# k's rest channels as row pairs in 64x64 tiles on TensorE, q's on VectorE, and the scores in 24 blocks of 32 rows

### Which function is being tuned?

```python
def conv(x, qkv_w, dw_w, proj_w, temperature):     # x is (2, 192, 256, 256), 8 heads of 24 channels
    qkv = einsum('oc,bchw->bohw', qkv_w, x)         # 192 -> 576 channels
    qkv = depthwise 3x3 convolution of qkv with dw_w, padding SAME
    q, k, v = split(qkv, 3, axis=1)
    # to (b, 8, 192, 256*256/8): a head is 24 channels times 8 chunks of 32 image rows
    q, k, v = (t.reshape(b, HEADS, c, -1) for t in (q, k, v))
    q, k = l2norm(q), l2norm(k)
    attn = softmax(einsum('bhcn,bhdn->bhcd', q, k) * temperature)
    out = einsum('bhcd,bhdn->bhcn', attn, v).reshape(b, c, h, w)
    return einsum('oc,bchw->bohw', proj_w, out)
result = x + conv(group_norm(x, 32 groups))         # all in float32
```

### Which lines change?

Roles of the two rest tiles are exchanged. `q_rest` becomes two slots of 256 pixels on 128 partitions, with seven taps on VectorE. `k_rest` becomes eight slots; its 128 partitions hold two groups of 32 channels, each with an even and an odd image row, and its taps are products in four 64x64 tiles of the array. The scores are made in 24 blocks of 32 rows of q, four of them side by side on 128 PSUM partitions. Softmax then works on 6 blocks of 128 partitions and not on 8 of 96.

```diff
-TILES = {"k0": (8, C, None), "q0": (4, 0, None), "k_rest": (4, C + P, CHUNK_HALVES), "q_rest": (4, P, ROW_PAIRS),
+TILES = {"k0": (8, C, None), "q0": (4, 0, None), "q_rest": (2, P, OWN_HALVES), "k_rest": (8, C + P, ROW_PAIRS),
...
-DVE_TILES = ["k0", "q0", "k_rest"]
+DVE_TILES = ["k0", "q0", "q_rest"]
...
+                        elif halves == OWN_HALVES:
+                            parts = [(bank[REST * half:REST * (half + 1), 0:W], col, REST, 2 * half + j, 1, g) for half in range(2)]
                         elif halves == ROW_PAIRS:
-                            parts = [(bank[REST * half:REST * (half + 1)], REST, s, g - 1 + half) for half in range(2)]
+                            parts = [(bank[QUAD * n:QUAD * (n + 1)], col + QUAD * (n // 2), QUAD, s, 2, g - 1 + n % 2) for n in range(4)]
...
+            def convolve_pairs(r, e):
...
+                for group in range(2):
+                    free_small(("pair", r, e, group))
                 for n in range(6):
                     ahead, dx = n // 3, n % 3
-                    mm = pe.matmul(small_bank(f), pair_diag[:, ahead, dx, :],
-                                   u["q_rest"][:, (r // 2 + ahead) % U_RING["q_rest"], 2 * j:2 * j + 2, dx:dx + W], start=n == 0, stop=n == 5)
-                mm.then_inc(small_ready, 1)
+                    for group in range(2):
+                        rows = slice(REST * group, REST * (group + 1))
+                        for half in range(2):
+                            s = 4 * e + 2 * half
+                            mm = pe.matmul(small_bank(("pair", r, e, group))[REST * half:REST * (half + 1)],
+                                           pair_diag[rows, ahead, dx, :],
+                                           u["k_rest"][rows, (r // 2 + ahead) % U_RING["k_rest"], s:s + 2, dx:dx + W],
+                                           start=n == 0, stop=n == 5)
+                        if n == 5:
+                            mm.then_inc(small_ready, 1)
...
             def make_scores(r):
-                for h in range(HEADS):
-                    heads = slice(HC * h, HC * (h + 1))
+                for i in range(ROW_BLOCKS):
                     for half in range(2):
-                        mm = pe.matmul(psum[0:LQ, 4 + h // 2, LK * (h % 2):LK * (h % 2 + 1)],
-                                       q_t[:, r % 2, half, heads, :].rearrange("p c s -> p (c s)"),
-                                       k_t[:, half, heads, :].rearrange("p c s -> p (c s)"),
-                                       start=r == 0 and half == 0 and h % 2 == 0, stop=r == ROWS1 - 1 and half == 1,
-                                       skip_group_check=True)
+                        for quad in range(4):
+                            n = 4 * i + quad
+                            h, c0 = n // 3, 8 * n
+                            to = psum[BLOCK * quad:BLOCK * (quad + 1), 4 + i // 2]
+                            k_parts = []
+                            if h <= V0_HEADS:
+                                k_parts += [k0_t[:, half, HC * h:min(HC * (h + 1), P), :]]
+                            if h >= V0_HEADS:
+                                k_parts += [k_rest_t[r % 2][:, half, max(HC * h - P, 0):HC * (h + 1) - P, :]]
+                            at = LK * (i % 2)
+                            for part, k_part in enumerate(k_parts):
+                                wide = k_part.shape[1] * CHUNKS
+                                mm = pe.matmul(to[:, at:at + wide],
                                               q_t[:, r % 2, half, c0:c0 + 8, :].rearrange("p c s -> p (c s)"),
                                               k_part.rearrange("p c s -> p (c s)"),
                                               start=r == 0 and half == 0 and i % 2 == 0 and part == 0,
                                               stop=r == ROWS1 - 1 and half == 1, skip_group_check=True)
+                                at += wide
...
             def by_pixels(r, fills):
                 first_conv(groups[1])
+                if r % 2 == 0:
+                    convolve_pairs(r, 1)
                 to_pixels("k0", r, (2, 3))
                 first_conv(groups[2])
                 to_pixels("q0", r, (0, 1))
+                if r % 2 == 0:
+                    pairs_to_pixels(r, 0)
                 first_conv(groups[3])
-                to_pixels("k_rest", r, (0, 1))
+                rest_to_pixels(r)
+                if r % 2 == 0:
+                    pairs_to_pixels(r, 1)
                 first_conv(groups[4])
-                if r % 2 == 0:
-                    convolve_row_pair(r, 1)
-                    to_pixels("q_rest", r, (0, 1))
                 make_scores(r)
...
+            def take_pair_pixels(r, e):
+                for half in range(2):
+                    f = ("k_rest", r, e, half)
+                    act.wait_ge(small_ready, small_index[f] + 1)
+                    for q in range(2):
+                        ins = act.activation(k_rest_t[q][:, half, :, 4 * e:4 * (e + 1)],
+                                             small_bank(f)[:, 256 * q:256 * (q + 1)].rearrange("p (s c) -> p c s", s=OWN), ACT.Identity)
+                    ins.then_inc(small_evac, 1)
+
+            def take_pairs(r, e):
...
+                for group in range(2):
+                    f = ("pair", r, e, group)
+                    act.wait_ge(small_ready, small_index[f] + 1)
+                    s = 4 * e + 2 * group
+                    act.activation(conv["k_rest"][0][:, s:s + 2, :], small_bank(f).rearrange("p (s w) -> p s w", s=2),
+                                   ACT.Identity).then_inc(small_evac, 1)
```

More of the change, by code:

```diff
@@ L37 @@
 LP = LK // 2
+ROW_BLOCKS = HEADS * LQ // P
+BLOCK = 32
 V0_HEADS = P // HC
@@ L52 @@
 LAST = len(TAPS) - 1
-CHUNK_HALVES, ROW_PAIRS = "own chunks, others", "even rows, odd rows"
-TILES = {"k0": (8, C, None), "q0": (4, 0, None), "k_rest": (4, C + P, CHUNK_HALVES), "q_rest": (4, P, ROW_PAIRS),
+CHUNK_HALVES, OWN_HALVES, ROW_PAIRS = "own chunks, others", "own chunks 0 and 1, 2 and 3", "32 channels of two rows"
+TILES = {"k0": (8, C, None), "q0": (4, 0, None), "q_rest": (2, P, OWN_HALVES), "k_rest": (8, C + P, ROW_PAIRS),
          "v0": (8, 2 * C, None), "v_rest": (4, 2 * C + P, CHUNK_HALVES)}
@@ L74, in tap_count @@
     return (len(TAPS) - FIRST_ON_DVE[m]) * r + k - FIRST_ON_DVE[m] + 1
-DVE_TILES = ["k0", "q0", "k_rest"]
-U_RING = {"k0": 4, "q0": 4, "k_rest": 4, "q_rest": 2}
+DVE_TILES = ["k0", "q0", "q_rest"]
+PIXEL_BANKS = {"k0": 4, "q0": 2, "q_rest": 1}
+U_RING = {"k0": 4, "q0": 4, "q_rest": 4, "k_rest": 2}
 def u_schedule():
     def fills(g):
-        tiles = STAGE2 if g >= SETS1 else ["q_rest"] + DVE_TILES if g % 2 else DVE_TILES
-        return [(g, m, j) for m in tiles for j in range(SLOTS[m] // 2)]
+        tiles = STAGE2 if g >= SETS1 else DVE_TILES + ["k_rest"] if g % 2 else DVE_TILES
+        return [(g, m, j) for m in tiles for j in range(FILLS[m])]
     first1 = fills(0) + fills(1) + fills(2)
@@ L105, in small_fill_schedule @@
     for r in range(ROWS1 + 1):
[L106 to L109, removed]
+        if r % 2:
+            order += [("k0", r - 1, 0), ("k0", r - 1, 1), ("pair", r - 1, 1, 0), ("pair", r - 1, 1, 1)]
+            order += [("k0", r - 1, 2), ("k0", r - 1, 3), ("q0", r - 1, 0), ("q0", r - 1, 1)]
+            order += [("k_rest", r - 1, 0, 0), ("k_rest", r - 1, 0, 1), ("q_rest", r - 1, 0)]
+            order += [("k_rest", r - 1, 1, 0), ("k_rest", r - 1, 1, 1)]
+        elif r:
+            order += [(m, r - 1, j) for m in DVE_TILES for j in range(PIXEL_BANKS[m])]
         if r < ROWS1:
             if r % 2 == 0:
-                order += [("row_pair", r, 0)]
+                order += [("pair", r, 0, 0), ("pair", r, 0, 1)]
             if r == 2:
@@ L145, in u_count @@
     def u_count(g, tile):
-        return u_index[g, tile, SLOTS[tile] // 2 - 1] + 1
+        return u_index[g, tile, FILLS[tile] - 1] + 1
     def set_count(g):
-        return max(n for f, n in u_index.items() if f[0] == g or f[:2] == (g + 1, "q_rest")) + 1
+        return max(n for f, n in u_index.items() if f[0] == g or f[:2] == (g + 1, "k_rest")) + 1
     def first_set(tile):
@@ L201, in conv_preact_core @@
         second_mem = sb("second_mem", [P, 8, W])
-        junk = [ao_main, ao_rest]
+        junk_more = sb("junk_more", [P, 2, W])
+        junk_spare = logits_mem[:, 4 * W:6 * W].rearrange("p (s w) -> p s w", w=W)
+        junk = [ao_rest[:, s] for s in range(4)] + [junk_more[:, s] for s in range(2)] + [junk_spare[:, s] for s in range(2)]
         u_start = {m: PAD * sum(U_RING[n] * SLOTS[n] for n in STAGE1[:i]) for i, m in enumerate(STAGE1)}
@@ L278, in conv_preact_core @@
         CONSTS, LATE_CONSTS = 6, 5
-        squares = [(m, r) for r in range(ROWS1) for m in STAGE1 if m != "q_rest" or r % 2 == 0]
+        squares = []
+        for r in range(ROWS1):
+            if r % 2 == 0:
+                squares += [("k0", r), ("q0", r), ("q_rest", r), ("set0", r)]
+            else:
```

(135 more changed lines are left out.)

175 lines of the change are left out of this document (80 added, 95 removed).

### What does the profiler show before the change?

One profiled execution on the slowest core, in us unless ns is written; L12 is line 12 of the kernel. 1 busy time (PEld: TensorE's weight loads), 2 busy tenths in 40 slices (PEclk: granted clock), 3 DMA queues, 4 the chain that ended last, 5 costly groups with the idle time before them and its releaser, 6 DMA issues.

```text
span 1866.3 us, 16328 instructions; the slowest of 8 cores (1816.1 to 1866.3 us)
## 1 busy us (share of the span) xinstructions
PE 1500.8 (80%) x5602; PEld 735.2 (39%) x5602; DVE 1627.9 (87%) x1175; ACT 1024.8 (55%) x2281; POOL 132.4 (7%) x145
## 2 busy tenths in 40 slices
PE   0003688899999998999998899998995888979887
PEld 0002235445445444544544445544351433323332
DVE  5785498998898898898999998899969999999970
ACT  0001558777677677667777777677454333433421
POOL 0000100000000000000000000000000001110111
PEclk9999899988887888888999987898786898999987
DMA  9996564454364363364373463373336899999998
GB/s 311 338 344 176 135 135 104 91 121 108 74 136 100 74 143 80 79 148 90 82 155 85 93 139 81 80 156 79 94 103 154 222 270 268 296 287 290 285 255 207
DMA packets 174178, 301.84 MB, mean 162 GB/s; under 512 B 9840, under 2 KB 150960, under 8 KB 164880
## 3 DMA queue, kind: packets, MB, share of 16 engines
q1 hardware_dynamic: 131904, 196.72, 38.5%
q0 software_dynamic: 26064, 78.91, 22.6%
q10 hardware_dynamic: 16128, 25.17, 4.2%
HBM read 183.32 MB, written 50.34 MB: 125 GB/s over the span
## 4 chain that ended last, share of the span: by engine, by line
PE 43%; DVE 20%; ACT 18%; DMA 12%; issue 7%; SPq 0%; POOL 0%; ACTq 0%; DVEq 0%; POOLq 0%
DVE conv_mem L1007 17%; PE psum L473 13%; PE psum L496 10%; PE psum L526 8%; PE psum L478 7%; DMA u_mem<-x_k 6%; ACT ao_main L717 5%; ACT u_mem L673 4%; DMA result<-second_mem 4%; PE psum L518 3%; ACT qk_mem L696 2%; ACT second_mem L742 2%; ACT ao_rest L717 2%; DVE qk_mem L926 2%; ACT result L730 1%
## 5 line engine op out<-in xcount | busy, mean ns | idle before, releaser
L1007 DVE SCALAR_TENSOR_TENSOR conv_mem<-u_mem,taps,conv_mem 128x1024 f32<-128x1024 f32 (+1 forms) x814 | 1304.3, 1675 | 7.6 <-ACT u_mem L673 6.7
L473 PE MATMUL psum<-x_ring,w_main 128*128 128x512 f32 (+1 forms) x1104 | 461.1, 677 | 110.1 <-ACT u_mem L673 97.2
L673 ACT ACTIVATE u_mem<-psum,u_bias 128x512 f32<-128x512 f32 x382 | 241.7, 686 | 289.6 <-PE psum L478 274.6
L473 PEld LDWEIGHTS psum<-x_ring,w_main 128*128 128x128 f32 (+1 forms) x1104 | 144.6, 179 | 306.6 <-issue 172.0
L478 PE MATMUL psum<-x_ring,w_rest 64*128 64x512 f32 (+1 forms) x1104 | 263.3, 702 | 0.0
L496 PE MATMUL psum<-u_mem,pair_diag 128*128 128x512 f32 x384 | 198.1, 672 | 27.7 <-ACT qk_mem L696 27.7
L526 PE MATMUL psum<-qk_mem 128*96 128x192 f32 x1024 | 202.5, 364 | 21.8 <-ACT qk_mem L696 21.8
L526 PEld LDWEIGHTS psum<-qk_mem 128*96 128x96 f32 x1024 | 185.7, 184 | 46.2 <-ACT qk_mem L696 26.0
L518 PEld LDWEIGHTS psum<-ident,conv_mem 128*128 128x128 f32 x1152 | 137.3, 150 | 139.3 <-issue 95.7
L518 PE MATMUL psum<-ident,conv_mem 128*128 128x128 f32 x1152 | 174.9, 301 | 11.5 <-ACT conv_mem L703 11.0
L717 ACT ACTIVATE ao_main<-conv_mem 128x256 f32<-128x256 f32 x448 | 181.3, 425 | 0.2
(11 more groups left out here) (97 smaller groups left out, 797.0 us busy)
## 6 DMA issues: line engine op xcount, KB each, us to landing
u_mem<-x_k SPq DMA_DIRECT2D x23, 2048.0 KB, 19.6
x_ring<-x_k SPq DMA_DIRECT2D x34, 1024.0 KB, 8.5
result<-second_mem POOLq DMA_DIRECT2D x32, 1024.0 KB, 7.6
x_ring<-x_v SPq DMA_DIRECT2D x18, 1024.0 KB, 16.4
x_ring<-x_k SPq DMA_DIRECT2D x68, 256.0 KB, 9.4
result<-second_mem POOLq DMA_DIRECT2D x32, 512.0 KB, 5.3
logits_mem<-second_mem POOLq DMA_DIRECT2D x32, 512.0 KB, 7.8
v_rows<-conv_mem SPq DMA_DIRECT2D x16, 1024.0 KB, 12.7
```

The lines of the kernel that those rows point to most:

```text
L473: pe.matmul(to, w_main[:, col:col + width], x_ring[:, x_set % 2, s:s + 3:2, :], start=True, stop=False)
L673: ins = act.activation(rows, bank, ACT.Identity, bias=u_bias[:, i:i + 1])
L1007: dve.scalar_tensor_tensor(acc, u[m][:, (g + dy) % 4, :, dx:dx + W], taps[:, i, k:k + 1], before, ALU.mult, ALU.add).then_inc(taps_done[m], 1)
```

### How fast was the old version?

| | |
|---|---|
| time, median of 2 runs | 1908.63 us (1893.86 to 1923.41) |
| profiled execution's own time | 1868.11 us |
| its span, slowest core (7); all cores | 1866.3 us; 1816.1 to 1866.3 us |
| granted TensorE clock, core 0, core 7 | 0.944, 0.879 |
| busy on core 7: TensorE, VectorE, ScalarE | 80%, 87%, 55% |
| stage 1, about | 250 to 1300 us |

### Faster or slower?

Change in run time: +2.4%.

| | before | after |
|---|---|---|
| median in the comparison | 1877.36 us (10 runs) | 1913.87 us (11 runs) |
| ratio to before, 95% interval | | 1.0237 [1.0194, 1.0280] |
| repeated beside the experiments | 1832.07 us (7 runs) | 1910.72 us (4 runs) |
| ratio there | | 1.0401 [1.0319, 1.0482] |
| profiled execution: spans of the cores | 1816.1 to 1866.3 us | 1894.0 to 1907.3 us |

The account below looks back on a forecast made before the run. Stage 1 was taken as bound by TensorE on the low-clock core, VectorE close behind. Its step falling from 35.7 to about 35 us, over 32 steps, gave 20 us or so less: 1888 us, range 1805 to 1965 us.

Parts of the forecast that it names:

- VectorE loses 3.7 us of a step: Stage 1, VectorE: seven taps shrink from 1024 to 512 elements, 0.53 us each; busy time falls from 32.5 to about 29 us.
- 0 to 1 us more for the quartered tiles: Stage 1, TensorE: row-pair work as 48 records of 64x64 instead of 12 full ones costs 0 to 1 us more a step.
- -1 to +2 us for the scores: Stage 1, TensorE: scores go from 32 records (6.56 us) to 108 narrow ones, changing a step by -1 to +2 us.
- Both small banks filled together cost about 1 us: Stage 1: both banks are filled together, then emptied by ScalarE, which may leave TensorE waiting about 1 us a step.
- A step goes from 33.8 to 31 to 33 us: Stage 1, sum of the terms on a high-clock core; on the low-clock core 35.7 to about 35 us.
- The core with the low clock sets the end, and there TensorE is the limit: Stage 1: core 7, at clock 0.83, takes 35.7 us a step with TensorE 94% busy and ends last.
- The way to the other side: Stage 1, TensorE: score records issue no faster than 0.1 us each, 4 us more a step; slower by over 2% had 0.23.

### Why was the prediction wrong?

The forecast was 1888 us, 1% faster than the 1908.63 us then known, with 1805 to 1965 us as the range. The measured 1913.87 us lies in that range, but the direction is the other one: the median of before over more runs is 1877.36 us, and the change made the kernel 2.4% slower.

The main cause: for `k0` and `q0` ScalarE makes the products of two taps, and GpSimd adds the second to the first by an accumulating transfer. The change moved the row-pair tile's fills (TensorE's 1x1 convolution into its ring) from the head of an odd set's fills to its end. The loads of two sets of image rows then start 2.3 us apart instead of 18.5 us, the accumulating transfer of `k0`'s second product takes about 12 us (11.4 to 13.0) instead of some 8 us in every second step, and ScalarE waits for it in its fixed order before it may write `q0`'s product into the same memory, with TensorE and VectorE behind it. Holding one of the two loads back, with nothing else changed, took the kernel from 1910.72 to 1826.97 us, the time of the kernel before (ratio 0.9996). Moving only the fills in the kernel before made it 2.7% slower, 1885.95 against 1832.07 us. Giving `q0`'s product memory of its own took the changed kernel to 1762.91 us with the loads still 1.9 us apart, so the slower transfer does its harm through that wait.

Step by step:

- "VectorE loses 3.7 us of a step" was right: taps of 512 elements took 743 ns against 1277 ns, and its busy time fell from 32.5 to 28.9 us a step. It bought nothing, as VectorE then waited for ScalarE's squares: 148 us and 38 us in 950, against 37.6 us.
- "0 to 1 us more for the quartered tiles" was right: 48 records of 64x64 took 5.38 us, where 12 full ones took 5.31 us, both at full clock. The row named for it, eight records of 64x64 in 1.29 us, would have given 1.3 us more for 48, so the 0 to 1 us was a guess that held and not a reading.
- "-1 to +2 us for the scores" was a little too cautious: 108 records took 4.16 us, against 5.44 us for the 32 records before at full clock, 1.3 us less. The feared issue limit of 0.1 us a record did not show: they came every 39 ns.
- "Both small banks filled together cost about 1 us" named the right place and missed the size. TensorE stood 4.74 us there in one traced step, and 56.8 us in 950 us in all, about 2 us a step, because ScalarE, which empties them, was itself held by the transfer. In the run with one load held back, where the transfer is short, this wait was 12.0 us in 850 us, 0.5 us a step.
- "A step goes from 33.8 to 31 to 33 us" is the step that failed. It was 35.5 us. The sum added busy times and let the busiest engine set the step. It held no term for the waits of ScalarE, which was 75% busy before and idle for 8.3 us a step. Part of that (30.9 us in 950, 1.1 us a step) was a wait for a transfer, and the change made that wait come in each step (26 times in 27 steps, against 14). Two things did so: the loads that collide in one step, and in the other less ScalarE work between the start of the transfer and the wait for it (`k_rest`'s first product of 1024 elements, 1142 ns, became `q_rest`'s of 512, 755 ns, and the wait for the row pair's products there fell from 90.7 to 2.3 us in 950). The first is shown by the runs with one load held back and with the fills alone moved. The second is read from the traces alone. On the core with the low clock the sum did not even add up: its own terms gave TensorE, there the limit, 0 to 4 us more, and yet the step was to fall from 35.7 to about 35 us.
- "The core with the low clock sets the end, and there TensorE is the limit" held for the kernel before: in its profiled execution core 7 at a clock of 0.879 took 1866.3 us and core 0 at 0.944 took 1816.1 us, and the medians were 1877 us in one comparison and 1832 us in the other. After the change it holds only weakly. In the profiled execution the cores ended within 13 us of each other at clocks of 0.93; cores at 0.88 ended between 1904.5 and 1927.4 us in another; and the kernel took 1913.87 and 1910.72 us in the two comparisons. That is also why the loss reads 2.4% in one and 4.0% in the other.
- The way to the other side that the forecast named, about 2030 us by narrow score records, did not come about: the kernel became slower by another mechanism.

The work that was taken away was real. With the wait removed altogether, by memory of its own for `q0`'s second product, the changed kernel took 1762.91 us, 3.5% less than the kernel before, in steps of 31.3 us, within the 31 to 33 us that the forecast's sum gave. So the step was where the sum had put it, but in a kernel with memory that the forecast did not have. How much of this the kernel before would gain from the same memory stays open, and with it what the lighter work alone is worth. How the two halves of the change, the exchanged rest tiles and the scores in 32-row blocks, share in it was not separated either.

The page "DMA: Bandwidth & Descriptors" of the Trainium skill says that each DMA engine takes turns, packet by packet, between the queues for which it has work (Queues, rings and completion order). The traces agree with it as far as they go: SyncE's loads and GpSimd's accumulating transfer are in different queues, and the latter took 12.8 us while 1.61 MB of the loads moved beside it and 6.9 us with none. No run here shows the turns themselves.

### What carries over to other kernels?

When a change exchanges two tiles or reorders a list of fills, look up what comes free at the last of them: here a list order decided when two loads start, and holding one of them back was worth 84 us. Before calling an engine with 75% busy time slack, list what it waits for in its program order; a wait for a transfer that the engine's own product set off shortly before is a latency of which more shows when the work in between is taken away. Here memory of its own for that product took 148 us off the changed kernel.

### What was not expected of the hardware?

- Records of 128x32 weights and mostly 192 columns follow each other every 39 ns (4.16 us for 108), with as many weight loads beside them; before, eight records of 64x64 took 1.09 us, 136 ns each.
- An accumulating transfer of 1 MB from on-chip memory to on-chip memory took 6.9 us alone and 12.8 us beside 3 MB of loads whose first parts had started 6 and 8 us earlier.
- The time before moved between 1832 and 1877 us (medians) with the conditions of the runs, that of the changed kernel by 3 us. That a kernel held by transfers and waits keeps its time where one held by TensorE does not is a reading of these two kernels, and no run tests it.
